# A kernel of gated attention and quantized feed-forward: first convolution tap by a stepped PSUM read, and quantized rows transposed by DMA

**Trace summary.** The page is one execution under the profiler, slowest core; times in us unless marked ns, Lnnn a source line. Parts: engine busy times, 40 slices in busy tenths (PEclk is TensorE's granted clock), DMA queues, the critical chain, the costliest instruction groups (busy, mean ns, idle before and its releaser), DMA issues.

```text
span 3160.2 us, 32417 instructions; the slowest of 8 cores (3129.2 to 3160.2 us)
## 1 busy us (share of the span) xinstructions
PE 2178.9 (69%) x9546; PEld 919.5 (29%) x9546; DVE 2120.9 (67%) x3081; ACT 1945.6 (62%) x1998; POOL 158.3 (5%) x410
## 2 busy tenths in 40 slices
PE   5745565665575666655666430159999999999999
PEld 0212222222232222222222210024444444444444
DVE  0248778877787777887787737686566565665663
ACT  0179887887888879878796514624544444445443
POOL 0001000010100100101011000000000000000000
PEclk8866677777686677777777665579999999999999
DMA  9600102002011020010100057201001000010000
GB/s 259 205 29 1 35 1 74 8 8 74 0 46 35 0 81 1 27 55 0 54 1 27 27 176 247 99 1 41 27 28 41 27 34 34 28 38 30 28 34 21
DMA packets 46171, 156.46 MB, mean 50 GB/s; under 512 B 5992, under 2 KB 6137, under 8 KB 41902
## 3 DMA queue, kind: packets, MB, share of 16 engines
q1 hardware_dynamic: 43054, 144.03, 13.7%
q0 software_dynamic: 2944, 10.36, 1.4%
HBM read 125.33 MB, written 33.57 MB: 50 GB/s over the span
## 4 chain that ended last, share of the span: by engine, by line
PE 45%; DVE 18%; ACT 13%; DVEq 7%; DMA 7%; issue 5%; ACTq 3%; SPq 2%; POOL 0%; POOLq 0%
PE psO L1400 14%; PE psH L1368 14%; DVE So L622 6%; DMA xmid<-xr 3%; DVEq L592 3%; PE psQ L907 3%; PE psH L1371 2%; DVE SC L611 2%; PE psTT L1386 2%; DVE cv L584 2%; PE psZv L870 2%; PE psR L283 2%; DVE psm L617 2%; DMA wst<-w1T 1%; ACT cg L740 1%
## 5 line engine op out<-in xcount | busy, mean ns | idle before, releaser
L1368 PE MATMUL psH<-w1q,q1f 128*128 128x512 bf16 x2048 | 489.7, 382 | 1.1 <-ACT iar L1304 1.1
L1400 PE MATMUL psO<-w2q,q2f 128*128 128x512 bf16 x2048 | 452.5, 379 | 0.0
L1312 ACT ACTIVATE h_act<-psH,cB 128x1024 bf16<-128x1024 f32 x128 | 142.8, 1116 | 394.0 <-PE psH L1371 393.7
L907 PE MATMUL psQ<-sq,gs_sb 128*32 128x512 bf16 x512 | 199.6, 560 | 221.2 <-ACT sq L787 221.2
L622 DVE TENSOR_TENSOR_SCAN So<-mask,psm 128x2063 bf16<-128x2063 bf16 x64 | 285.3, 4458 | 9.3 <-issue 0.5
L1400 PEld LDWEIGHTS psO<-w2q,q2f 128*128 128x128 bf16 x2048 | 196.6, 98 | 229.1
L898 PE MATMUL psYa<-SC,bd_sb 128*128 128x256 bf16 x512 | 87.6, 329 | 237.4 <-DVE SC L626 237.4
L1368 PEld LDWEIGHTS psH<-w1q,q1f 128*128 128x128 bf16 x2048 | 186.4, 98 | 222.8 <-issue 36.6
L749 ACT ACTIVATE tb<-phi 128x2048 f32<-128x2048 f32 x64 | 121.9, 1905 | 112.8 <-DVE phi L576 112.6
L870 PE MATMUL psZv<-hbf,win 128*128 128x512 bf16 x512 | 173.4, 500 | 14.9 <-ACT cs L724 12.7
L584 DVE SCALAR_TENSOR_TENSOR cv<-zv,wcv_sb,cv 128x512 f32<-128x512 f32 x192 | 144.1, 751 | 56.7 <-POOLq L479 47.2
(11 more groups left out here) (191 smaller groups left out, 3807.2 us busy)
## 6 DMA issues: line engine op xcount, KB each, us to landing
wmh<-wmod SPq DMA_DIRECT2D x16, 1536.0 KB, 25.3
x_sb<-x SPq DMA_DIRECT2D x32, 512.0 KB, 6.2
xr<-x SPq DMA_DIRECT2D x64, 256.0 KB, 2.9
xmid<-xr SPq DMA_DIRECT2D x64, 256.0 KB, 3.2
wst<-w1T SPq DMA_DIRECT2D x16, 1024.0 KB, 5.4
wst<-w2T SPq DMA_DIRECT2D x16, 1024.0 KB, 6.0
x_sb<-xmid SPq DMA_DIRECT2D x32, 512.0 KB, 3.2
out<-x_sb SPq DMA_DIRECT2D x32, 512.0 KB, 2.7
```

The lines of the kernel that those rows point to most:

```text
L907: i = e.matmul(psQ[0:K, :], gs_sb[:, oc * K:(oc + 1) * K], sq[:, k * T:(k + 1) * T], start=(oc == 0 and k == 0), stop=(oc == 7 and k == 7))
L1312: e.activation(out=h_act[:, p * D:(p + 1) * D], in_=psY[:, (p % 2) * D:(p % 2) * D + D], func=AF.Gelu, scale=col(cB[u % 4], 13))
L1368: e.matmul(ph, q1f[:, fc * 128:(fc + 1) * 128], w1q[:, fc * FF + n0:fc * FF + n0 + 512], start=(fc == 0), stop=False)
L1400: i = e.matmul(ph, q2f[:, fc * 128:(fc + 1) * 128], w2q[:, fc * D + nn * 512:fc * D + (nn + 1) * 512], start=(fc == 0), stop=(fc == 31))
```

**Timings so far.**

| what | value |
|---|---|
| median of 3 runs | 3161.47 us (3158.08 to 3167.83) |
| profiled execution, its own time | 3161.71 us |
| its span on the slowest core | 3160.2 us |
| PE / DVE / ACT / POOL busy | 2178.9 / 2120.9 / 1945.6 / 158.3 us |
| attention stage, 900 to 1300 us: PE / DVE / ACT busy | 247.1 / 319.2 / 333.4 of 400 us |
| the same stretch: granted TensorE clock, DMA share | 0.71, 0.10 |
| feed-forward, 2500 to 2700 us: PE / DVE / ACT busy | 200.0 / 120.2 / 92.3 of 200 us |
| the same stretch: granted TensorE clock, DMA share | 1.00, 0.09 |
| DMA over the whole span | 156.46 MB in 46171 packets |

**Computes.**

```python
z = x @ in_proj_w                                   # D = 1024 -> 2*D + 32
z = conv(pad(z, 3), conv_w, groups=2*D + 32) + conv_b   # causal, 4 taps a channel
x_val, x_gate, s_raw = z[..., :D], silu(z[..., D:2*D]), z[..., -32:]
...                       # phi, sin, cos, polynomial, cumsum over the rows, rms, out_proj
x = x + ga * attn(h)

def act_quant(x):
    scale = 127.0 / clip(max(abs(x), axis=-1), 1e-05)
    return clip(round(x * scale), -128, 127) / scale
def bitlinear(x, w, b):
    return act_quant(rmsnorm(x)) @ weight_quant(w).T + b
h = _layernorm(x) * (1 + cb) + sb
x = x + gb * bitlinear(gelu(bitlinear(h, w1, b1)), w2, b2)      # 1024 -> 4096 -> 1024
```

**Modification.** The first tap writes its output side by side, and instead reads PSUM with a step of two columns (`dei` splits even and odd columns of the input, `two` the halves of the output). In the feed-forward the TensorE transposes of q1h and q2h and the ScalarE evictions of them go; VectorE takes the 1536 away in a second pass in place, writing bfloat16, and a transposing DMA on SyncE's queue writes q1f (256 KB) and q2f (1 MB) from it. The transposes of one row tile now wait for the products that read q1f and q2f before, and the product that reads q2f waits for the whole of it. The transpose of the 128 x 1 column of scales stays on TensorE, with a PSUM tensor of its own.

```diff
--- before.py
+++ after.py
@@ -731,14 +731,12 @@
                     e.wait_ge(v_poly, G - 1)
                     e.wait_ge(v_cv, G - 1)
                 e.copy(out=zv_sb[b][:, 3:3 + T], in_=psZv[:])
-                e.activation(out=cv_sb[b][:].rearrange("p (r j) -> p j r", r=2),
-                             in_=psZv[:].rearrange("p (j r) -> p j r", r=2),
+                e.activation(out=two(cv_sb[b][:]), in_=dei(psZv[:]),
                              func=AF.Identity, scale=wcv_sb[:, oc * 4 + 3:oc * 4 + 4],
                              bias=col(cbv_sb, oc)).then_inc(a_zv, 1)
                 e.wait_ge(p_zg, G + 1)
                 e.copy(out=zg_sb[b][:, 3:3 + T], in_=psZg[:])
-                e.activation(out=cg_sb[b][:].rearrange("p (r j) -> p j r", r=2),
-                             in_=psZg[:].rearrange("p (j r) -> p j r", r=2),
+                e.activation(out=two(cg_sb[b][:]), in_=dei(psZg[:]),
                              func=AF.Identity,
                              scale=wcv_sb[:, (8 + oc) * 4 + 3:(8 + oc) * 4 + 4],
                              bias=col(cbv_sb, 8 + oc)).then_inc(a_zg, 1)
@@ -969,8 +967,7 @@
             xs = x_sb
             NXS = len(xs)
             psO = SB.enter_context(nc.psum_tensor("psO", [128, 1024], F32))
-            psTT = [SB.enter_context(nc.psum_tensor(f"psTT{i}", [128, 1024], F16))
-                    for i in range(2)]
+            psIa = SB.enter_context(nc.psum_tensor("psIa", [128, 128], BF16))
             bnst = sb("bnst", (128, 12), F32, SB)
             cb1B = sb("cb1B", (128, D), F32, SB)
             sbB = sb("sbB", (128, D), F32, SB)
@@ -1007,15 +1004,14 @@
             v_q1 = sem("v_q1")
             v_ia = sem("v_ia")
             v_q2 = sem("v_q2")
+            v_hfree = sem("v_hfree")
             v_out = sem("v_out")
             a_sq1 = sem("a_sq1")
             a_sq2 = sem("a_sq2")
-            a_t1 = sem("a_t1")
-            a_t2 = sem("a_t2")
+            d_t1 = sem("d_t1")
+            d_t2 = sem("d_t2")
             a_ia = sem("a_ia")
             a_g = sem("a_g")
-            p_t1 = sem("p_t1")
-            p_t2 = sem("p_t2")
             p_ia = sem("p_ia")
             p_h = sem("p_h")
             p_o = sem("p_o")
@@ -1149,13 +1145,35 @@
                 e.dma_start(out=out_d[u * 128:(u + 1) * 128, :],
                             in_=xs[u % NXS][:]).then_inc(d_out[u % NXS], 16)
 
+            def b_t1(e, u):
+                e.wait_ge(v_q1, u + 1)
+                if u:
+                    e.wait_ge(p_h, 4 * u)
+                    e.wait_ge(d_t2, 16 * (u - 1))
+                e.dma_start_transpose(out=q1f[:].rearrange("p (c r) -> p c r", c=8),
+                                      in_=q1h[:].bitcast(BF16)).then_inc(d_t1, 16)
+
+            def b_t2(e, u):
+                e.wait_ge(v_q2, u + 1)
+                if u:
+                    e.wait_ge(p_o, u)
+                e.wait_ge(d_t1, 16 * min(u + 2, NU))
+                e.dma_start_transpose(out=q2f[:].rearrange("p (c r) -> p c r", c=32),
+                                      in_=q2h[:].bitcast(BF16)).then_inc(d_t2, 16)
+
             def b_sync(e):
                 for u in range(min(NXS, NU)):
                     b_load(e, u)
-                for u in range(NU):
-                    b_store(e, u)
-                    if u + NXS < NU:
-                        b_load(e, u + NXS)
+                b_t1(e, 0)
+                for i in range(NU + 1):
+                    if i + 1 < NU:
+                        b_t1(e, i + 1)
+                    if i:
+                        b_store(e, i - 1)
+                    if i < NU:
+                        b_t2(e, i)
+                    if i and i - 1 + NXS < NU:
+                        b_load(e, i - 1 + NXS)
                 for s in range(min(NXS, NU)):
                     e.wait_ge(d_out[s], 16 * ((NU - 1 - s) // NXS + 1))
 
@@ -1216,9 +1234,12 @@
                 e.drain()
                 quant_scale(e, c, 6, 7, 8)
                 if u:
-                    e.wait_ge(p_t1, u)
+                    e.wait_ge(d_t1, 16 * u)
                 e.tensor_scalar(out=q1h[:], in0=hln[:], scalar1=col(c, 8),
                                 scalar2=1536.0, op0=ALU.mult, op1=ALU.add)
+                e.drain()
+                e.tensor_scalar(out=q1h[:].bitcast(BF16), in0=q1h[:], scalar1=-1536.0,
+                                scalar2=None, op0=ALU.add)
                 e.tensor_tensor(out=x[:], in0=x[:], in1=b2gbB[:], op=ALU.add)
                 e.drain().then_inc(v_q1, 1)
                 e.wait_ge(a_sq1, u + 1)
@@ -1250,12 +1271,19 @@
                 e.drain()
                 quant_scale(e, c, 15, 16, 17)
                 if u:
-                    e.wait_ge(p_t2, 4 * u)
+                    e.wait_ge(d_t2, 16 * u)
                 for p in range(2):
                     e.tensor_scalar(out=q2h[:, p * 2048:(p + 1) * 2048],
                                     in0=h_act[:, p * 2048:(p + 1) * 2048],
                                     scalar1=col(c, 17), scalar2=1536.0,
-                                    op0=ALU.mult, op1=ALU.add).then_inc(v_q2, 1)
+                                    op0=ALU.mult, op1=ALU.add)
+                e.drain().then_inc(v_hfree, 1)
+                for p in range(2):
+                    i = e.tensor_scalar(
+                        out=q2h[:, p * 2048:(p + 1) * 2048].bitcast(BF16),
+                        in0=q2h[:, p * 2048:(p + 1) * 2048],
+                        scalar1=-1536.0, scalar2=None, op0=ALU.add)
+                i.then_inc(v_q2, 1)
                 e.wait_ge(a_sq2, 4 * u + 4)
                 e.reduce_sum(out=col(c, 18), in_=c[:, 20:24], axis=AX)
                 e.drain()
@@ -1294,21 +1322,15 @@
                              accum_out=col(cB[u % 4], 10))
                 e.drain().then_inc(a_sq1, 1)
 
-            def ba_t1(e, u):
-                e.wait_ge(p_t1, u + 1)
-                if u:
-                    e.wait_ge(p_h, 4 * u)
-                e.activation(out=q1f[:], in_=psTT[0][:], func=AF.Copy, bias=-1536.0) \
-                    .then_inc(a_t1, 1)
+            def ba_ia(e, u):
                 e.wait_ge(p_ia, u + 1)
-                e.activation(out=iar[u % 2][0:1, :],
-                             in_=psTT[1][0:1, 0:128].bitcast(BF16), func=AF.Copy) \
+                e.activation(out=iar[u % 2][0:1, :], in_=psIa[0:1, :], func=AF.Copy) \
                     .then_inc(a_ia, 1)
 
             def ba_gelu(e, u, p):
                 e.wait_ge(p_h, 4 * u + p + 1)
                 if p == 0 and u:
-                    e.wait_ge(v_q2, 2 * u)
+                    e.wait_ge(v_hfree, u)
                 e.activation(out=h_act[:, p * D:(p + 1) * D],
                              in_=psY[:, (p % 2) * D:(p % 2) * D + D],
                              func=AF.Gelu, scale=col(cB[u % 4], 13))
@@ -1317,47 +1339,28 @@
                              func=AF.Square, accum_out=col(cB[u % 4], 20 + p))
                 e.drain().then_inc(a_sq2, 1)
 
-            def ba_t2(e, u, p):
-                e.wait_ge(p_t2, 4 * u + p + 1)
-                e.activation(out=q2f[:, p * D:(p + 1) * D], in_=psTT[p % 2][:],
-                             func=AF.Copy, bias=-1536.0).then_inc(a_t2, 1)
-
             def b_scalar(e):
                 ba_sq1(e, 0)
-                ba_t1(e, 0)
+                ba_ia(e, 0)
                 for i in range(NU + 1):
                     for p in range(4):
                         if i < NU:
                             ba_gelu(e, i, p)
-                        if i:
-                            ba_t2(e, i - 1, p)
                         if p == 2 and i + 1 < NU:
                             ba_sq1(e, i + 1)
                     if i + 1 < NU:
-                        ba_t1(e, i + 1)
-
-
-            def bp_t1(e, u):
-                e.wait_ge(v_q1, u + 1)
-                if u >= 2:
-                    e.wait_ge(a_t2, 4 * (u - 2) + 3)
-                elif u:
-                    e.wait_ge(a_t1, u)
-                for j in range(8):
-                    i = e.transpose(psTT[0][:, j * 128:(j + 1) * 128],
-                                    q1h[:, j * 128:(j + 1) * 128], ident_h[:])
-                i.then_inc(p_t1, 1)
+                        ba_ia(e, i + 1)
+
+
+            def bp_ia(e, u):
                 e.wait_ge(v_ia, u + 1)
-                if u >= 2:
-                    e.wait_ge(a_t2, 4 * (u - 1))
-                elif u:
+                if u:
                     e.wait_ge(a_ia, u)
-                e.transpose(psTT[1][0:1, 0:128].bitcast(BF16), iacol[u % 2][:],
-                            ident[:]).then_inc(p_ia, 1)
+                e.transpose(psIa[0:1, :], iacol[u % 2][:], ident[:]).then_inc(p_ia, 1)
 
             def bp_w1(e, u, p):
                 if p == 0:
-                    e.wait_ge(a_t1, u + 1)
+                    e.wait_ge(d_t1, 16 * (u + 1))
                     e.wait_ge(a_ia, u + 1)
                 if 4 * u + p >= 2:
```

(25 more changed lines are left out.)

**Predicted.** ScalarE and VectorE were taken to bound the attention, TensorE the feed-forward. From 3161 us, less 45 for the tap and 68 for the transposes, plus 8 for the last tile, came 3056 us, range 3010 to 3260.

**Effect.** The kernel now needs 2.7% less time.

| kernel | time, median | ratio to before, 95% interval |
|---|---|---|
| before | 3164.51 us | |
| changed | 3077.61 us | 0.9726 (0.9695 to 0.9758) |

The change makes the kernel 2.7% faster, 87 us. The profiled execution has a span of 3070.8 us on its slowest core. The feed-forward gave the larger share of the gain. The table takes, for every core, the first product of the feed-forward (the first `psH` matmul in its timeline) as the border; the figures are means of the eight cores.

A forecast was written before the change was run, and what follows sets the result against it.

The forecast's parts named there:

- TensorE bound the feed-forward: Feed-forward: TensorE's transposes take 2.2 us of a 33.5 us row tile, all on the path; 31 tiles give 68 us.
- ScalarE's evictions: Feed-forward: ScalarE's evictions of the transposes were not on the path, so no gain was counted for them.
- The transposing DMA is hidden: Feed-forward: the 1 MB transpose has 15.5 us to land and may be up to 2.8 times slower than 5.4 us.
- the forecast's scale: Feed-forward DMA: a plain store of 512 KB takes 2.7 us, so 1 MB would take 5.4 us.
- The way to the other side: Feed-forward: 1 MB transpose takes 27 us, each tile waits 11.5 us, kernel ends at 3414 us; slower had chance 0.28.
- The bare transpose of the last tile: End of the feed-forward: only the last tile shows its transposing DMA unhidden, costing about 8 us.
- The first tap: the term that was too high: Attention: two instructions in 64 groups save 0.55 us each, 70 us of ScalarE, of which 45 us count.
- ScalarE and VectorE share the bound: Attention: ScalarE is over 80% busy, both wait for each other; the 111.3 us phi wait takes back part of the saving.

**Why the prediction was right in direction and a little too high.**

**The forecast.** It gave 105 us less, 3056 us; 87 us less were measured, 3077.6 us. The direction and the range held.

**The main cause: TensorE bound the feed-forward, and 40 transposes a tile left it.** The forecast took 2.2 us a tile as their share, 68 us for 31 tiles, and gave 8 back for the last: 60 us. The tile went from 33.50 to 31.26 us and the feed-forward from 1118.7 to 1059.1 us, 59.6 less. With the DMA transposes alone the kernel took 3113.2 us, 55 us less (47 to 62). With 40 transposes a tile put back on TensorE, whose results nobody reads, the feed-forward took 1127.7 us: the whole gain is gone, and the last tile's wait for its DMA (7.8 us) comes on top. ScalarE's evictions (130.9 us for q2f and 32.9 for q1f) were still absent in that kernel, so they were worth nothing: they had not been on the path, as the forecast said.

**The transposing DMA is hidden: right, with half of the slack used.** The forecast gave it 15.5 us for 1 MB, and 15.0 are there. It lands 7.4 us after its issue, where a plain 1 MB by the forecast's scale would have taken 5.4; how fast a transposing DMA is, the forecast had left open. By the Trainium skill, DMA: Bandwidth & Descriptors, section Latency and other measured facts, a transposing DMA runs at 261 GB/s, or at 350 to 400 where the data are contiguous; by that, 1 MB would take an estimated 4 us or less. The trace shows 7.4 us to landing, 142 GB/s, and 5.6 us of SyncE's queue, 188 GB/s, so here the measurement decides.

**The way to the other side, a slow transpose, was right in kind and too low in size.** The forecast named a DMA of 27 us that makes TensorE wait for the overrun in every tile. With the transpose done three times in series, 21.2 us, TensorE waited 6 to 7 us a tile, which is what 21.2 us overrun the 15.0 by. It also ran the next matmuls at a lower granted clock: 0.50, its lower level of 1.2 GHz, in the first 3 us, 0.56 in the mean of the next 3, and 1.00 after that. The second product's busy time rose by 72 us over the kernel. The forecast's slow case had the wait and not the clock.

**The bare transpose of the last tile: right.** 8 us were forecast, and the only wait for a transpose in the kernel is 9.5 us.

**The first tap: the term that was too high.** The forecast took 0.55 us an instruction, 70 us of ScalarE in all, and counted 45 for the kernel. The row taken for a side-by-side activation, 712 ns, was a copy with a scale; the tap also adds a bias, and the same function side by side from SBUF takes 799 ns. In the mean of the eight cores the tap fell by 476 ns for the value and 461 for the gate, 60 us of ScalarE in 64 groups. The stepped read alone gave the kernel 37 us (31 to 43). That is 62% of the 60, and the forecast's 45 of 70 is 64%: the share was met, but the forecast had worked it out from nothing, so that is luck. What was off is the price of the side-by-side tap, and the term came out 8 us too high. The other 10 of the 18 us between forecast and result have no cause shown: 59.6 us of the feed-forward and 37 of the tap make 97, where 87 (77 to 96) were timed. In the profiles the feed-forward starts 10 to 14 us later in both kernels with DMA transposes than in their partners without (2037 and 2027 us, 2004 and 1990), but at 1991 us in the one that had the transposes put back beside the DMA, so the scatter of the start may be all there is to it.

**What took the rest.** The forecast said that ScalarE and VectorE share the bound and that waiting for VectorE's phi (the phase that ScalarE's sines read) takes part of the saving back. That was half of it. ScalarE's wait for phi grew from 111.3 to 140.1 us, over all groups. But with one convolution tap of VectorE left out, 1.5 us a group and 96 us in all, the kernel gained only 12 us (6 to 19), so VectorE wasn't what most groups waited for. In four of eight groups the stepped read shortened the group by 1.8 us together, and by 3.3 us with the lighter VectorE: there VectorE became the next bound. In two groups it brought 0.03 us together; the chain of waits there runs through the store and reload of the residual tile (DMA xmid<-xr, then DMA xr<-x). In a third it brought 0.13 us, and there the chain runs through the normalization and first product of the next tile. That the residual tile's round trip is the cause in its two groups is read from the chain; no run removed it, and in one of the two a lighter VectorE helped as well. In the last group the stepped read brought 3.0 us, three times what ScalarE saves there, and that stays open.

**Why one pair of profiles misled.** The two profiles put the gain ahead of the feed-forward at 23 us. Four profiled kernels with the stepped read start the feed-forward at 1990 to 2004 us and the two without it, with the full VectorE, at 2027 and 2037; the mean difference is 35 us and fits the timed 37. The scatter goes with the residual tile's transfers: in the two kernels with the stepped read that start at 2002 and 2004 us, a store xmid<-xr took 3.5 us to land in the median, and 3.3 in the two at 1990 and 1991. No run tested that.

**What to carry to other kernels.**

Before moving work from a bound engine to the DMA, write down the stretch between its earliest start and its reader, and compare it with a landing time; here 7.4 us within 15 cost nothing, and 21 us cost the overrun and a slow clock on top. For a side-by-side price, take a row of the same function with the same operands, not merely of the same shape. Where a stage has groups of several kinds, price a saving group by group from the chain of waits: here a saving on the busiest engine was worth next to nothing in the groups whose chain runs through a DMA, and in four others about half of it came back, as the second engine stood close behind.

**What the runs showed of the hardware that was not expected.**

- The same split of even and odd columns had two prices, by where the stepping lies. ScalarE's 512 float32 columns written alternately into two halves in SBUF took 1,261 ns; the same columns read from PSUM with a step of two and written side by side took 782 ns, not more than the 799 ns of a side-by-side read from SBUF. No run tried another stepped write. The Trainium skill, SBUF — State Buffer, section Door 1: The DMA port swizzle, says that consecutive accesses within one 16-byte line of SBUF run at full rate and that each change of line costs. The old write, which changed line with every element, agrees with that.
- A transposing DMA of 1 MB kept SyncE's queue busy for 5.55 us, where a plain 512 KB store took 0.34 us of it; the load behind it was issued at 2517.36 us, once the 5.55 us from 2511.72 were over.
- With the transpose done three times in series, TensorE's granted clock stood at 0.50 in the 3 us after a wait of 7 us, 0.56 in the next 3, and 1.00 after that. In the changed kernel the like is seen once, behind the 9.5 us at the end: windows of its trace (stretch and length, busy time of PE, PEld, DVE, ACT and POOL with their instructions, then the granted clock, DMA share and GB/s).

```profile
3041.00:3050.40 9.40, 0.00 (x0) 0.00 (x0) 1.28 (x1) 0.00 (x0) 0.00 (x0) 0.68 0.78 167
3050.40:3053.40 3.00, 2.91 (x7) 1.02 (x8) 0.00 (x0) 0.00 (x0) 0.00 (x0) 0.50 0.00 0
3053.40:3056.40 3.00, 3.00 (x13) 1.26 (x12) 0.00 (x0) 0.00 (x0) 0.00 (x0) 0.81 0.00 0
3056.40:3066.00 9.60, 9.60 (x46) 4.35 (x45) 0.00 (x0) 0.00 (x0) 0.00 (x0) 1.00 0.00 0
```
